# A graph network on one core: in the last walk SyncE fetches one set of rows in 64, and VectorE adds the eighth set's scores apart

**Profiler page.** One profiled execution on the slowest core, in us unless ns is written; L12 is line 12 of the kernel. 1 busy time (PEld: TensorE's weight loads), 2 busy tenths in 40 slices (PEclk: granted clock), 3 DMA queues, 4 the chain that ended last, 5 costly groups with the idle time before them and its releaser, 6 DMA issues. The chain is left out here.

```text
span 10197.9 us, 150658 instructions
## 1 busy us (share of the span) xinstructions
PE 5133.4 (50%) x25833; PEld 4712.4 (46%) x25834; DVE 4069.1 (40%) x6469; ACT 1689.2 (17%) x4546; POOL 7419.4 (73%) x7849
## 2 busy tenths in 40 slices
PE   4455566644445665444445553333333155555655
PEld 3444456544444554444444443333333145544555
DVE  4555522322222443222223332222222566666777
ACT  0111111100000110000000221111111134343455
POOL 7777777677777776777777637777777567777776
PEclk7666667666677776666777756666656576666666
DMA  4222222222222222222222135554555242222222
GB/s 97 55 55 55 59 63 65 57 54 54 54 54 56 65 65 54 54 54 54 54 55 55 45 80 133 131 133 130 133 130 134 68 63 54 54 54 54 54 65 61
DMA packets 831260, 731.13 MB, mean 72 GB/s; under 512 B 392748, under 2 KB 679467, under 8 KB 830411
## 3 DMA queue, kind: packets, MB, share of 16 engines
q0 software_dynamic: 250944, 516.04, 20.8%
q1 hardware_dynamic: 499968, 166.62, 7.1%
q10 hardware_dynamic: 79794, 42.71, 1.4%
HBM read 587.70 MB, written 137.01 MB: 71 GB/s over the span
## 5 line engine op out<-in xcount | busy, mean ns | idle before, releaser
L616 PE MATMUL ps<-ring,onehot 128*128 x18880 | 3671.4, 376 | 3211.2 <-SPq L375 2669.9
L616 PEld LDWEIGHTS ps<-ring,onehot 128*128 128x128 f32 x18880 | 3462.3, 284 | 3401.6 <-issue 3401.4
L546 POOL DMA_INDIRECT ring<-z_rows,idx_ring x1564 | 1475.6, 943 | 661.5 <-issue 476.5
L546 POOL DMA_INDIRECT ring<-wh_rows,idx_ring x1563 | 1475.7, 944 | 578.0 <-issue 473.6
L546 POOL DMA_INDIRECT ring<-x_rows,idx_ring x1539 | 1452.1, 944 | 489.8 <-issue 464.3
L546 POOL DMA_INDIRECT ring<-h_rows,idx_ring x1539 | 1452.3, 944 | 489.1 <-issue 463.6
L546 POOL DMA_INDIRECT ring<-in_x,idx_ring x1539 | 1457.5, 947 | 470.5 <-issue 464.0
L1206 DVE SCALAR_TENSOR_TENSOR onehot<-key,first_node,ps 128x1024 f32<-128x1024 f32 x1180 | 1509.3, 1279 | 683.5 <-issue 656.8
L1218 DVE TENSOR_TENSOR acc<-acc,ps 128x129 f32 x1178 | 337.6, 287 | 3128.3 <-PE ps L616 3088.3
L1665 DVE TENSOR_TENSOR_SCAN work<-onehot,work,ps 128x1024 f32<-128x1024 bf16 x195 | 457.7, 2347 | 1448.1 <-PE ps L619 1448.1
L619 PE MATMUL ps<-ident,ring 128*128 128x128 f32 x1568 | 385.9, 428 | 1202.9 <-SPq L375 1202.9
(11 more groups left out here) (180 smaller groups left out, 3364.6 us busy)
## 6 DMA issues: line engine op xcount, KB each, us to landing
max_rows<-ring SPq DMA_DIRECT2D x392, 256.0 KB, 3.9
onehot<-starts_dram SPq DMA_DIRECT2D x196, 256.0 KB, 3.7
ring<-in_x SPq DMA_DIRECT2D x3072, 0.5 KB
ring<-h_rows SPq DMA_DIRECT2D x3072, 0.5 KB
ring<-x_rows SPq DMA_DIRECT2D x3072, 0.5 KB
ring<-z_rows,idx_ring POOLq DMA_INDIRECT x1564
ring<-wh_rows,idx_ring POOLq DMA_INDIRECT x1563
ring<-in_x,idx_ring POOLq DMA_INDIRECT x1539
```

Of the source, the lines that this page charges most:

```text
L546: pool.indirect_dma_start(ring[:, r * J + j, 0:cols], None, table[q], bass.IndirectOffsetOnAxis(idx_ring[:, r, j:j + 1], 0)).then_inc(gath ...
L616: return nc.tensor.matmul(o, lhsT, rhs, start=start, stop=stop)
```

**Old kernel.**

| | us |
|---|---|
| median of 3 runs | 10200.81 (10198.62 to 10200.98) |
| the profiled execution's own time | 10199.66 |
| its span | 10197.9 |
| POOL busy | 7419.4 (73%) |
| PE busy | 5133.4 (50%) |
| DVE busy | 4069.1 (40%) |
| ACT busy | 1689.2 (17%) |

**Task.**

```python
Wh = h @ W
a_src, a_dst = (a[0, :F_OUT], a[0, F_OUT:])
score = Wh[row] @ a_src + Wh[col] @ a_dst
edge_e = jnp.exp(-jax.nn.leaky_relu(score, negative_slope=ALPHA))
e_rowsum = jax.ops.segment_sum(edge_e, row, num_segments=n)
h_prime = jax.ops.segment_sum(edge_e[:, None] * Wh[col], row, num_segments=n)
h_prime = h_prime / e_rowsum[:, None]
return jax.nn.elu(h_prime)
```

**Modification.**

`GAT` joins `HELPED`. SP takes the node indices of the helped set from the column words in DRAM (one word of every eight, 128 of them) instead of from an input, and its rows are 130 words long instead of 128. GpSimd issues seven gathers instead of eight in one chunk of eight, 24 times in the walk. TensorE reads the eighth set's place through a helper function, as in the other walks. The eighth set's column scores may now lie behind the ring, so VectorE adds the first seven with one instruction and the eighth with another, whose place is worked out in registers.

```diff
@@ -54,7 +54,7 @@
 
 SAGE1, SAGE2, GIN, EDGE, GAT = range(5)
 
-HELPED = (SAGE1, SAGE2, GIN)
+HELPED = (SAGE1, SAGE2, GIN, GAT)
 PAIR = 2 * RING
 PAIRS = LAPS // 2
 HELP_SLOT = RING * J
...
@@ -311,6 +311,12 @@
                 return before + sets_of_walk(q, r)
             return before + J * (lap + 1)
 
+        def last_place(c):
+
+            far = ((c & (PAIR - 1)) + 1) >> 3
+            return ((c & (RING - 1)) * J + (J - 1) + far + (far & (c >> 3))).with_bounds(
+                min_val=0, max_val=HELP_SLOT + 1)
+
         def settle(engine):
 
             engine.sem_inc(S["settled"], 1)
...
@@ -374,16 +380,22 @@
                 sp.wait_ge(gathered[r], 16 * to)
                 sp.sem_inc(S["chunks_here"], 1)
 
-            def stage_help(m):
-                sp.dma_start(help_idx[0:1, :], A["help_src"][ds(m, 1), :]).then_inc(S["help_here"], 16)
+            def stage_help(q, m):
+                frm = A["help_src"]
+                if q == GAT:
+                    frm = col_dram[0:PAIRS * PAIR * CHUNK].rearrange("(m i p j) -> m i p j", i=PAIR, p=P, j=J
+                                                                     )[:, PAIR - 1, :, J - 1]
+                with nc.allow_non_contiguous_dma(reason="one word of every eight in the last layer"):
+                    sp.dma_start(help_idx[0:1, :], frm[ds(m, 1), :]).then_inc(S["help_here"], 16)
 
             def help_rows(q, m, slot, first, n):
+                cols = ROW if q == GAT else D
 
                 _, nodes = nc.values_load_multi_w_load_instructions(
                     help_idx[0:1, first:first + n], engines=[mybir.EngineType.SP])
                 for i, node in enumerate(nodes):
                     p = first + i
-                    sp.dma_start(ring[p:p + 1, HELP_SLOT + slot, 0:D],
+                    sp.dma_start(ring[p:p + 1, HELP_SLOT + slot, 0:cols],
                                  table[q][ds(node.with_bounds(min_val=0, max_val=NODES - 1), 1), :]
                                  ).then_inc(S["helped"], 16)
 
...
@@ -406,9 +418,9 @@
                             help_rows(q, m, slot, done, HELP_BATCHES[i])
                             done += HELP_BATCHES[i]
                         if i == len(HELP_BATCHES) - 1 and more:
-                            stage_help(m + 1)
-
-                stage_help(0)
+                            stage_help(q, m + 1)
+
+                stage_help(q, 0)
                 with sp.Fori(0, PAIRS // 2 - 1) as i:
                     for slot in range(2):
                         pair(2 * i + slot, slot)
...
@@ -521,7 +533,7 @@
             load(by_chunk(col_dram)[:, 0:LAPS, :], as_chunks(words_dst)[:, 0:LAPS, :], "col_out")
             load(by_chunk(col_dram)[:, LAPS:CHUNKS, :], as_chunks(words_dst)[:, LAPS:CHUNKS, :], "cols_out")
             sp.wait_ge(S["col_out"], 16)
-            feed_gathers(GAT)
+            feed_helped(GAT)
 
 
             full = N_NODES // P
...
@@ -640,9 +652,7 @@
                     for j in range(J):
                         place = at + j
                         if j == J - 1 and q in HELPED:
-
-                            far = ((c & (PAIR - 1)) + 1) >> 3
-                            place = (at + (J - 1) + far + (far & (c >> 3))).with_bounds(min_val=0, max_val=HELP_SLOT + 1)
+                            place = last_place(c)
                         last = mm(ps[:, buf, 0:D + 1], onehot[:, buf, j, :],
                                   ring[:, ds(place, 1), 0:D + 1].rearrange("p o f -> p (o f)"),
                                   start=j == 0, stop=j == J - 1)
...
@@ -1266,8 +1276,10 @@
                     chain.done()
                     link(v.tensor_reduce(score[:, buf, :], products, mybir.AxisListType.X, ALU.add))
                     dve.wait_ge(S["chunks_here"], c + (GAT * CHUNKS + 1))
-                    link(v.tensor_tensor(score[:, buf, :], score[:, buf, :],
-                                         ring[:, ds((c & (RING - 1)) * J, J), D + 1], ALU.add))
+                    up(v.tensor_tensor(score[:, buf, 0:J - 1], score[:, buf, 0:J - 1],
+                                       ring[:, ds((c & (RING - 1)) * J, J - 1), D + 1], ALU.add))
+                    link(v.tensor_tensor(score[:, buf, J - 1:J], score[:, buf, J - 1:J],
+                                         ring[:, ds(last_place(c), 1), D + 1], ALU.add))
                     v.scalar_tensor_tensor(out=score[:, buf, :], in0=score[:, buf, :], scalar=LRELU_SLOPE,
                                            in1=score[:, buf, :], op0=ALU.mult, op1=ALU.max
                                            ).then_inc(S["scores_ready"], 1)
...
@@ -1287,7 +1299,7 @@
                 dve.wait_ge(S["cols_out"], 16)
                 step(1, 1, c, False)
                 with dve.Fori(0, GAT_LOOP) as i:
-                    chain.enter(i, 6 * 4)
+                    chain.enter(i, 6 * 5)
                     run(range(2, 8), 6 * i)
                     chain.leave(GAT_LOOP)
                 run(range(6 * GAT_LOOP + 2, STEPS), 0, gat_last_third)
```

**Estimate beforehand.** GpSimd's back-to-back gathers were taken to bound the kernel where the change acts. 10200.8 - 29.9 (gathers) + 6 (start) + 1.6 (end) = 10178.5 us; predicted 10179 us, range 10172 to 10191.

**Outcome.** About level: a run takes 0.14% less time than it did.

The kernel after takes 10184.19 us (median of 20 runs, 10181.84 to 10187.74) against 10199.04 us before (20 runs, 10196.31 to 10201.99): 14.9 us less, a ratio of 0.9986 with a 95% interval of 0.9980 to 0.9992. The profiled execution took 10182.15 us, its span is 10180.4 us.

A forecast was written before the change was run, and what follows sets the result against it.

The forecast's parts named there:

- faster by over 0.2%: Whole kernel: time below the 0.2% bound of 10180.4 us, chance 0.6; within 0.2% had 0.35, slower 0.05.
- the 24 gathers less: GpSimd's last walk: one gather in 64 goes in each of 24 pairs of laps, 24 x 1.247 = 29.9 us less.
- The start: Start of the last walk: SP's 20-row batches make announcements of chunks 1 to 5 late, 6 us lost once.
- VectorE's step: VectorE in the last walk: second addition of about 0.17 us plus register work, 0.4 us more a step, within its waiting.
- The tail: Behind the last gather: some four VectorE steps exposed, each 0.4 us longer, 1.6 us added.
- The slack of 1.08 us a step: VectorE late in the walk: 103.4 us waiting for SP over 96 steps, room for the 0.4 us added a step.
- The strongest way to the other side: Last third of the walk: register arithmetic over 1 us a step makes VectorE the bound, about 10215 us; slower had 0.05.

**Why the prediction was right, and the sizes it had wrong.**

The forecast was 10179 us, 10172 to 10191 us, with 0.6 on "faster by over 0.2%". Measured are 10184.2 us, 14.9 us or 0.14% less than before. The time lies in the range; the likelier side of the 0.2% line was the wrong one. The gain was forecast at 22.3 us, half as much again as came. The forecast started from 10200.8 us, the median of three runs; that of twenty is 1.8 us lower, so a little of the error in the gain doesn't show in the time.

- **The main cause is the 24 gathers less.** That GpSimd issues gathers back to back and sets the walk's pace, so that each one left out is worth its whole spacing, was right: 1539 instead of 1563 of them at 1.248 us from start to start, 30.0 us. With SP's help put in alone, VectorE's addition left as it was (this leaves out the right column scores of the 24 helped sets), the kernel took 10178.0 us against 10198.2 us before.
- **Half of the 30 us came back, at the walk's two ends, and both terms were sized too small.** 9.9 us of stalls were added at the start (forecast: 6) and 5.0 us at the end (forecast: 1.6). 30.0 - 9.9 - 5.0 = 15.1 us. The two parts of the change made one at a time nearly add up to it: the help alone gave 20.2 us, the split addition alone cost 5.9 us, and together that is 14.3 us against 14.9 us measured for both.
- **The start.** That SP's help would make the announcements late of chunks already in the ring, and so hold up the steps that free it, was right. After the change VectorE's additions waited 4.0, 2.9 and 4.6 us for SP in the walk's first 91 us, and before not at all there. With the help alone the stalls were 18.5 us, with the help taken out of the first pair of laps only they fell from 18.9 to 10.4 us. VectorE's longer step matters little beside it: alone, with no help at all, it raised them from 9.0 to 10.6 us, and on top of the help from 18.5 to 18.9 us. So nearly all of the 9.9 us is the term that was forecast as 6. One part of SP's work was not in the forecast's account: ahead of its first announcement SP loads the indices of the rows that it will fetch, which held its queue for 12.05 us, and the first announcement came about 14 us later than before, counted from the first gather. This is longer than each of the three waits. By that estimate the late first announcement could explain them all; the row batches, which space the announcements by 10.3 to 10.9 us, keep SP from catching up. No run parts the two.
- **VectorE's step.** The forecast was 0.4 us more a step; it is 0.63 us (4.88 to 5.51 us). The addition of one column is 0.14 us of it, near the 0.17 us supposed, but the place that it reads is worked out in registers between the two additions: 0.49 us, visible as 0.47 us of idle time that ends with "issue", in which VectorE's queue shows register operations on the line of the second addition. With the place made plain and the additions still apart, the kernel took 10200.6 us, with the arithmetic 10204.1 us. The Trainium skill (Perfetto Trace Analysis, Sequencer Loop) says that an engine instruction is pushed into a queue and a control instruction is carried out by the sequencer itself; that agrees with a gap that is there with the arithmetic and not without it.
- **The tail.** The forecast took four steps of 0.4 us behind the last gather. With the additions apart and no help, the tail grew from 36.1 to 39.6 us; with the help alone it stayed at 36.0 us; with both it is 41.1 us. So 3.5 us are the longer steps themselves (five of them at 0.63 us are 3.2 us), and some 1.5 us come only when both are there. The trace shows what the two do together. Before, VectorE still waited for a chunk at 10160.89 us, just ahead of the last gather. After, its last wait for SP ended at 10081.13 us; from there no addition waited for SP again, and VectorE was behind when the last gather was issued. Against the kernel with the additions apart and no help, the wait for the same chunk ended 2.65 us nearer to the last gather: 1.4 us because SP announced the chunk late, 1.25 us because a gather is left out behind it. There VectorE had 1.54 us of waiting left before the end. That leaves it 1.1 of the 1.5 us behind. The slack of 1.08 us a step that the forecast leaned on is a mean over chunks with one and two steps. It kept GpSimd from stalling, as forecast, but it was not enough to bring VectorE level by the end. (The forecast took 0.13 us a step off it for the faster gathers; by its own numbers, 29.9 us over 295 steps, it is 0.10 us. That changes nothing in the sum.)
- **The strongest way to the other side**, VectorE as the bound of the whole last third at over 1 us more a step, did not come: its step grew by 0.63 us, and no gather in that third was held up.

What stays open is how the stalls at the start divide between the late first announcement and the row batches, and where the last 0.4 us of the tail come from.

**What to carry to other kernels.**

Work taken off the bounding engine is worth its full rhythm only while the pipeline is full; price the fill and the drain by themselves, since there what is put on the helpers can lie on the path: here they gave back 15 of 30 us. Count all of a helper's work at the start, the loads that prepare it too, and look at what stands ahead of its first announcement. An engine with slack on average can still be behind at the end, and what it is behind by is exposed. Two things suggest themselves that no run here tried: to work out the second addition's place ahead of the first or ahead of a wait that is there anyway, and to announce the first chunk before waiting for the helper's indices. For a helper that starts late, let the bounding engine do the first round itself, as the run did that helped from the second pair on and took 10178.5 us.

**What the runs showed of the hardware that was not expected.**

- Arithmetic in registers between two VectorE instructions that do not need each other cost 0.49 us a step, over three times the 0.14 us of the instruction that it served. The row of that instruction (163 ns busy) doesn't show it; its column of idle time does (46.2 us before 97 instances).
- SP's index load for the help (128 single words out of DRAM) held SP's queue for 12.05 us when it was issued at 8222.39 us, right behind the store of the column words; later loads of the same form took 0.56 to 0.59 us. The Trainium skill (Perfetto Trace Analysis, DMA Instruction — HWDGE) says that the window shown for such an instruction is the time in which the sequencer waits for and uses the descriptor generator, and not the movement of data. The window was 20 times longer for the same 128 words. What it waited for is not shown; a 588 KB piece of the store, 19.8 us from issue to landing, was under way meanwhile. VectorE's first addition of the walk did not suffer (it came 0.74 us after its operand was ready, as against 0.76 us before), but the first announcement stood behind this load, and every later one of the first pair behind the first.
